# Layer 0 attention: ScalarE takes queries and keys out of the bank in one copy, GpSimd makes the two masked copies of the keys

**Profile.** The page is one execution under the profiler, slowest core; times in us unless marked ns, Lnnn a source line. Parts: engine busy times, 40 slices in busy tenths (PEclk is TensorE's granted clock), DMA queues, the critical chain, the costliest instruction groups (busy, mean ns, idle before and its releaser), DMA issues.

```text
span 1326.5 us, 26122 instructions
## 1 busy us (share of the span) xinstructions
PE 1192.9 (90%) x9810; PEld 880.4 (66%) x9810; DVE 854.9 (64%) x1609; ACT 652.6 (49%) x1186; POOL 415.2 (31%) x539
## 2 busy tenths in 40 slices
PE   7999968999998889998999999489999999677776
PEld 4566637777776478885666666378888888445454
DVE  1532117899996664453333333389999998599996
ACT  2222228889885223222333333167777777455454
POOL 1110022332330247700000000656665653155553
PEclk9899979999999989999999999689999999999999
DMA  7332144446650122201222222201011100000001
GB/s 255 106 134 89 72 163 146 137 128 202 208 160 2 48 100 104 100 1 48 87 88 88 88 88 76 68 25 34 25 34 33 34 26 1 1 13 28 28 25 36
DMA packets 64329, 103.86 MB, mean 78 GB/s; under 512 B 9104, under 2 KB 47680, under 8 KB 63696
## 3 DMA queue, kind: packets, MB, share of 16 engines
q1 hardware_dynamic: 50800, 58.14, 13.3%
q0 software_dynamic: 13408, 44.05, 10.5%
HBM read 60.22 MB, written 41.94 MB: 77 GB/s over the span
## 4 chain that ended last, share of the span: by engine, by line
PE 74%; DVE 10%; ACT 6%; issue 5%; POOL 2%; DMA 1%; SPq 1%; POOLq 0%; DVEq 0%; ACTq 0%
PE banks L973 9%; PE banks L802 7%; PE banks L983 5%; PE banks L810 5%; PE banks L760 4%; PE banks L844 4%; PE banks L831 4%; PE banks L634 4%; PE banks L625 3%; PE banks L819 2%; DVE fp L1732 2%; PE banks L657 2%; PE banks L908 2%; PE banks L906 2%; PE banks L907 2%
## 5 line engine op out<-in xcount | busy, mean ns | idle before, releaser
L1430 DVE TENSOR_REDUCE rmax<-banks 128x16 f32<-128x2048 f32 x64 | 146.6, 2291 | 57.6 <-PE banks L760 57.5
L503 POOL DMA_INDIRECT yrow<-placed_y,place x64 | 63.7, 995 | 289.6 <-DMA placed_y<-ey 273.7
L802 PE MATMUL banks<-ident,prob 128*128 128x128 f32 x1024 | 140.0, 280 | 15.3 <-ACT prob L1110 11.7
L1110 ACT COPY prob<-banks 128x512 f32<-128x512 f32 x256 | 138.0, 591 | 19.7 <-PE banks L802 19.2
L1437 DVE TENSOR_TENSOR prob<-banks,rmax 128x2048 f32<-128x2048 f32 x64 | 146.4, 2287 | 1.1
L973 PE MATMUL banks<-w_sb,exT 128*128 x288 | 137.3, 600 | 0.6 <-ACT exT L1232 0.6
L802 PEld LDWEIGHTS banks<-ident,prob 128*128 128x128 f32 x1024 | 112.9, 142 | 29.3 <-ACT prob L1110 18.8
L1137 ACT ACTIVATE prob<-prob 128x2048 f32<-128x2048 f32 x64 | 122.7, 1918 | 18.9 <-DVE prob L1437 18.9
L1667 DVE SCALAR_TENSOR_TENSOR eact<-etanh,banks 128x256 f32<-128x256 f32 x72 | 30.3, 421 | 135.2 <-ACT etanh L1244 135.2
L1025 PE MATMUL banks<-wgu_q,fxT 128*128 128x512 bf16 x256 | 67.7, 390 | 34.7 <-DVE fp L1732 33.4
L983 PEld LDWEIGHTS banks<-w_sb,ehT 128*128 128x128 f32 x288 | 54.6, 190 | 38.8 <-issue 35.0
(11 more groups left out here) (216 smaller groups left out, 2726.7 us busy)
## 6 DMA issues: line engine op xcount, KB each, us to landing
placed_x<-zeros SPq DMA_DIRECT2D x8, 1152.0 KB
ex<-placed_x SPq DMA_DIRECT2D x72, 128.0 KB, 2.1
placed_y<-ey SPq DMA_DIRECT2D x72, 128.0 KB, 1.7
qkv_table<-trec SPq DMA_DIRECT2D x16, 512.0 KB, 2.6
w_sb<-in_w SPq DMA_DIRECT2D x10, 512.0 KB, 4.4
wst<-in_w_gu POOLq DMA_DIRECT2D x4, 1024.0 KB, 6.1
out<-resid SPq DMA_DIRECT2D x32, 128.0 KB, 1.7
w_sb<-in_w SPq DMA_DIRECT2D x10, 256.0 KB, 4.8
```

The costliest lines, as they stand in the source:

```text
L503: pool.indirect_dma_start(yrow[:, b, c, :], None, placed_y, bass.IndirectOffsetOnAxis(ap=place[:, s, c:c + 1].bitcast(U32), axis=0))\
L802: mm = pe.transpose(PS[:, 4 + r % 2, c * P:(c + 1) * P], prob[:, b, 4 * r + c, :], ident[:])
L1110: nc.scalar.copy(prob[:, b, 4 * r:4 * r + 4, :].rearrange("p a n -> p (a n)"), PS[:, 4 + r % 2, :]).then_inc(a["pT"], 1)
L1430: dve.tensor_reduce(rmax[:], sc, AX.X, ALU.max).then_inc(a["rmax"], 1)
```

**Starting point.**

- median of 3 runs: 1328.84 us (1327.9 to 1329.53)
- the profiled execution's own time: 1328.43 us
- its span in the trace: 1326.5 us
- busy: PE, DVE, ACT, POOL: 1192.9 us (90%), 854.9 us (64%), 652.6 us (49%), 415.2 us (31%)
- from 360 to 400 us (40 us of layer 0 attention): PE, DVE, ACT, POOL: 37.71, 36.78, 34.56, 11.69 us

**Task.**

```python
def reference(x, ...):
    h = _L0_tok_ref(x, ...)        # codebook rows by token id, then a gelu MLP
    h = h + _L0_attn_ref(_layernorm(h, axis=-1), g_ln, Wq, Wkv, Wo)
    h = h + _L0_ffn_ref(_layernorm(h, axis=-1), ...)     # 8 routed experts (top 2), 2 shared
    h = h + _L1_attn_ref(_layernorm(h, axis=-1), ...)    # keys and values quantized
    h = h + _L1_ffn_ref(_layernorm(h, axis=-1), ...)
    return h

def _L0_attn_ref(x, g_ln, Wq, Wkv, Wo):                  # 32 sequences x 128 tokens x 256, 16 heads of 16
    xn = (x - mu) * jax.lax.rsqrt(var + EPS) * g_ln
    q = (xn @ Wq) ...
    k, v = jnp.split(xn @ Wkv, 2, axis=-1)
    dots = jnp.einsum('bhid,bhjd->bhij', q, k) * DH ** (-0.5)
    dots = jnp.where(causal, mask_value, dots)
    attn = jax.nn.softmax(dots, axis=-1)
    out = jnp.einsum('bhij,bhjd->bhid', attn, v)
    return out.transpose(0, 2, 1, 3).reshape(b, n, d) @ Wo
```

**Patch.** ScalarE copies all 512 columns of bank 6, queries and keys, into `qk_0` with one instruction, unscaled. `qk_0` lies in `mxT`, a tensor that the routing steps use behind the attention. GpSimd, at the head of each of its steps, makes the two masked copies of the keys from `qk_0`, with the factor 1/4 in the mask (`half_0`), where ScalarE had it in the queries. Matmuls read the queries from `qk_0`. TensorE may put new transposes into the bank once the one copy is done (`a["q"]`), where it waited for the keys before (`a["k"]`). GpSimd waits for `weights_ready` ahead of the attention, and the first `route_copy` that writes the other half of `mxT` waits for the last scores and keys.

```diff
--- before.py
+++ after.py
@@ -99,6 +99,7 @@
         minus_z = sb("minus_z", [P, 1])
         half = sb("half", [P, 2])
         half_s = sb("half_s", [P, 2])
+        half_0 = sb("half_0", [P, 2])
         gw = sb("gw", [P, KD, E])
         gbias = sb("gbias", [P, E])
         rank = sb("rank", [P, E])
@@ -159,6 +160,7 @@
                 oT = sb("oT", [P, KD, P], at=a_)
                 with ExitStack() as a0_:
                     record = sb("record", [P, RING, REC], at=a0_)
+                    qk_0 = mxT[:, 1].rearrange("p k n -> p (k n)").rearrange("p (b k n) -> p b k n", b=2, k=2 * KD)
                     logT = record[0:E, (SEQ - RING) % RING, :].rearrange("p (b n) -> p b n", b=2)
                 with ExitStack() as a1_:
                     stats = sb("stats", [P, 6], at=a1_)
@@ -468,7 +470,16 @@
             def attention(layer):
                 a = A[layer]
 
+                def record_keys(s, b):
+                    if has(s):
+                        seen(pool, a["q"], s)
+                        seen(pool, a["s_psum"], s - 2)
+                        for e in range(2):
+                            ins = pool.tensor_scalar(k_pair[:, b, :, e, :], qk_0[:, b, KD:, :], half_0[:, e:e + 1], 0.0, ALU.mult, ALU.add)
+                        ins.then_inc(a["k"], 1)
+
                 def step(s, b):
+                    record_keys(s + 2, b)
                     if layer == 0 and has(s + AHEAD):
                         if has(s + AHEAD - 2):
                             pool.wait_ge(gathered[(s + AHEAD) % 2], pair(s + AHEAD - 2) * 16 + 16)
@@ -530,6 +541,7 @@
                 else:
                     skewed(pool, quant_step, SEQ, 6, 0)
 
+            pool.wait_ge(weights_ready, 1)
             attention(0)
             pool.wait_ge(A[0]["y_psum"], SEQ)
             for e in range(NS):
@@ -757,7 +769,8 @@
                         for kb in range(KD):
                             for n in range(4):
                                 rows = slice(32 * n, 32 * n + 32)
-                                mm = pe.matmul(PS[:, n, kb * 2 * P:(kb + 1) * 2 * P], qT[rows, b, kb, :],
+                                q = qT[rows, b, kb, :] if layer else qk_0[rows, b, kb, :]
+                                mm = pe.matmul(PS[:, n, kb * 2 * P:(kb + 1) * 2 * P], q,
                                                k_pair[rows, b, kb].rearrange("p e k -> p (e k)"),
                                                start=False, stop=(kb == KD - 1), tile_position=(32 * n, 0))
                         mm.then_inc(a["s_psum"], 1)
@@ -765,7 +778,7 @@
                 def record_turn(s):
                     if has(s):
                         pe.wait_ge(gathered[s % 2], pair(s) * 16 + 16)
-                        seen(pe, a["k"], s - 1)
+                        seen(pe, a["q"], s - 1)
                         seen(pe, a["resid"], s - 6)
                         for k in range(2 * KD):
                             mm = pe.transpose(PS[:, 6, k * P:(k + 1) * P], record[:, s % RING, k * P:(k + 1) * P], ident[:])
@@ -837,7 +850,7 @@
                         seen(pe, a["oT"], s)
                         seen(pe, a["resid"], s - 1)
                         if layer == 0:
-                            seen(pe, a["k"], s + 5)
+                            seen(pe, a["q"], s + 5)
                         else:
                             seen(pe, a["pT"], s + 2, 4, 4)
                         for k in range(KD):
@@ -1114,11 +1127,8 @@
                         seen(act, a["qk_psum"], s)
                         seen(act, a["s_psum"], s - 2)
                         if layer == 0:
-                            nc.scalar.mul(qT[:, b].rearrange("p k n -> p (k n)"), PS[:, 6, 0:D], DH ** -0.5).then_inc(a["q"], 1)
-                            k = PS[:, 6, D:2 * D].rearrange("p (k n) -> p k n", k=KD)
-                            for e in range(2):
-                                ins = nc.scalar.mul(k_pair[:, b, :, e, :], k, half[:, e:e + 1])
-                            ins.then_inc(a["k"], 1)
+                            seen(act, a["k"], s - 2)
+                            nc.scalar.copy(qk_0[:, b].rearrange("p k n -> p (k n)"), PS[:, 6, :]).then_inc(a["q"], 1)
                         else:
                             for k in range(KD):
                                 ins = nc.scalar.activation(qT[:, b, k, :], PS[:, 6, k * P:(k + 1) * P], ACT.Identity,
@@ -1178,6 +1188,9 @@
 
             def route_copy(g):
                 if has(g, G):
+                    if g == 1:
+                        act.wait_ge(A[0]["s_psum"], SEQ)
+                        act.wait_ge(A[0]["k"], SEQ)
                     seen(act, M["log_psum"], g - 2, 1, 1, G)
                     for k in range(KD):
                         seen(act, M["xT_psum"], g, k + 1, KD, G)
@@ -1305,6 +1318,7 @@
                 dve.tensor_copy(column_b[:, c, :], column[:])
             dve.tensor_scalar(bq_scaled[:], bqk[:, 0:KD], DH ** -0.5, None, ALU.mult)
             dve.tensor_scalar(half_s[:], half[:], kvs[:, 0:1], None, ALU.mult)
+            dve.tensor_scalar(half_0[:], half[:], DH ** -0.5, None, ALU.mult)
             after_me(dve.reciprocal(kvinv[:], kvs[:]))
             dve.tensor_scalar(kbias[:], bqk[:, KD:2 * KD], kvinv[:, 0:1], kvz[:, 0:1], ALU.mult, ALU.add)
             dve.tensor_scalar(bv[:], bv[:], kvinv[:, 0:1], kvz[:, 0:1], ALU.mult, ALU.add)
```

**Predicted.** The prediction took the layer 0 loop through GpSimd's keys and record gather as the bound: 0.63 + 0.54 + 0.1 + 1.21 + 0.3 + 4.8 landing, 7.6 us a turn, 31 turns, 31.5 us later; 1360 us, range 1342 to 1384.

**After the run.** The edit cost 1.2% of the run time.

| | before | after |
|---|---|---|
| median | 1328.77 us (1327.9 to 1329.53, 4 runs) | 1344.94 us (1344.27 to 1346.35, 4 runs) |
| span of the profiled execution | 1326.5 us | 1343.7 us |

The ratio is 1.0125, 95% interval 1.011 to 1.014: slower by 16.2 us, which is about 1.2%, clear of the spread of the runs and under 2%.

What follows compares the result with a forecast made beforehand.

Steps and rivals of the forecast that it cites:

- ScalarE saves up to 0.46 us a sequence, hidden behind the wait: Layer 0 attention: one 512-column copy, 0.54 us, replaces three that held the bank from 338.86 to 339.86; saving hidden.
- The loop through GpSimd (transposes, copy, keys, issue, landing) bounds the step at 7.6 us a turn: Layer 0: GpSimd masks keys before issuing the next record's gather, which the next transposes wait for; 7.6 us a turn.
- The landing was taken as 4.8 us: Record gather's landing in the loop: 4.1 at least, 5.0 median before; 4.8 assumed as other traffic spreads over more time.
- The two key operations: GpSimd's key masking in each turn of the loop: 1.21 us for two operations of 0.607 each.
- Handover and issue: Two estimated terms of the loop: 0.1 us handover after ScalarE's copy, 0.3 us ahead of the gather's issue.
- transposes and copy: First terms of the loop: 0.63 us from record transposes to copy, then 0.54 us for ScalarE's copy.
- 31 turns of 7.6 us, 31.5 us more in all: Layer 0 record transposes: 31 turns from 188.7 add 235.6 us, ending at 424.3 instead of 392.8.
- The forecast's 6.58 us a sequence before the change: Average spacing of layer 0 record transposes in the kernel before: (392.8 - 188.7) / 31.
- these first gathers now go one behind the other: Start of layer 0 attention: even the first gathers, which ran ahead of the data before, are now issued serially.
- 1360 us and 0.91 for slower: Whole kernel: predicted time 1360 us, range 1342 to 1384, with chance 0.91 of being slower.
- the one that was given 0.03: Whole kernel: the outcome "same", given chance 0.03, beside faster 0.06 and slower 0.91.
- The strongest way to the other side, that the gather still lands in time, 1318 us: GpSimd starts sooner or landing is shorter; 0.46 us less in some 25 sequences gives 1318 us; faster had chance 0.06.

**Why the prediction was right, and where its sizes were off.**

**The main cause of the measured outcome is the place of the record gather in GpSimd's order.** The change puts GpSimd's key masking, which waits for ScalarE's copy of record s + 2, ahead of the gather of record s + 3 (s counts the steps of the attention loop, one sequence each). A gather that was free of the data becomes a link of a loop: record transposes, copy, keys, issue, landing, next transposes. With one wait added to the kernel before, and no work moved, it took 1344.4 us, the same as with the change (1344.9), against 1328.1. With the change made and the gathers put ahead of the keys it took 1320.7 us. So the order costs all of it, and more than the 16.2 us that show, since it also hides the 7.4 us that the same keys and copies gained over the kernel before once the gathers stood ahead of them.

**ScalarE saves up to 0.46 us a sequence, hidden behind the wait: right.** ScalarE's hold of the bank fell from 1.00 to 0.48 us. Once the gathers were ahead of the keys a steady step took 6.53 us instead of 6.82, that is 0.29 less. Of the 0.52 us not all is had: with the gathers ahead, VectorE's two passes over the scores (2.29 us each) and its small work fill the step; in one such turn that was read, it has no wait from 246.59 us to its next pass at 252.86, 6.27 us later. In the changed kernel as it is, nothing of it shows.

**The loop through GpSimd (transposes, copy, keys, issue, landing) bounds the step at 7.6 us a turn: right loop, too long.** The 26 turns behind the sixth record averaged 6.96 us, and TensorE waited for a gather in 31 of all 32 turns. One turn read in full took 6.69: 0.69 from transposes to copy, 0.69 to the keys, 1.09 to the gather's issue, 4.22 to the next transposes. Three terms were too large. The landing was taken as 4.8 us, for the reason that the same other traffic would be spread over more time; it took 4.18 in this turn and 4.4 in the median. What the traces show is that the late gather no longer has a transfer of SyncE, which loads weights and stores zeros in this stage, right behind it: before the change, gathers with one 0.5 to 0.6 us behind them landed after 5.4 to 7.7 us, those without after 4.1 to 4.4. The two key operations were taken from the same shape in layer 1, 0.607 us each, and took 0.48 (0.95 for both instead of 1.21). Handover and issue, two estimates of 0.4 in all with no row behind them, were 0.10 and 0.14. These three make 1.04 us of the turn; transposes and copy took 0.11 more than forecast, and 4.22 holds 0.04 behind the landing. That leaves the 0.89 us between the forecast's sum, 7.58, and 6.69.

**31 turns of 7.6 us, 31.5 us more in all: the start right by luck, the steady turns much too dear, and the sum twice too large.** 15.25 us were lost between the first and the last record transposes. In the first five distances a turn of 7.6 gives 38.0 us, and 38.1 were measured against 26.6 before: 11.5 us lost, as the forecast's length would have it. But the turns came to that length by other terms: TensorE still ran at its lower clock (granted 0.50), so that 1.20 us instead of 0.63 lay between transposes and copy in the first turn, and the third turn had a landing of 5.9; this made up for the keys and the other landings, which were shorter than forecast. In the 26 steady turns the forecast's length gives 197.6 us, 20.4 more than the 177.2 before, and 180.9 were measured, 3.7 more (6.96 a turn against 6.82), since the loop came out just longer than the chain that it replaced. So the whole miss lies in the length of the steady turn. The forecast's 6.58 us a sequence before the change was an average over both parts; apart they were 5.3 and 6.8 us.

At the start the kernel before had nothing else to wait for: it had five gathers out in 9.6 us and did its second record transposes 2.46 us behind the first; after the change, 7.45 us behind. The prediction said that these first gathers now go one behind the other, and that is the larger part of the loss. With three gathers issued ahead of the first keys and all else as changed, the kernel took 1331.1 us, 3.1 more than the kernel before instead of 16.2.

**1360 us and 0.91 for slower.** The measured 1344.9 us lies near the lower end of the range of 1342 to 1384. It is slower beyond its interval, but by about 1.2%; where "same" means within 2%, the outcome is the one that was given 0.03.

The Trainium skill, page "DMA: Bandwidth & Descriptors", section "Anatomy of one DMA — SWDGE (gpsimd) path", splits such a transfer into a fixed part of about 2.0 us and the bytes at 436 GB/s. By that, an estimate for the 512 KB of a record gather is 3.2 us. The trace has 4.18 us from the start of the issue in the turn read, 1.0 us more; GpSimd is busy with the issue for 0.98 of them, and 3.2 are left behind it. The median after the change, 4.4 us, lies 0.2 us above the 4.18, and the longest, 5.9, 1.7 above.

**The strongest way to the other side, that the gather still lands in time, 1318 us:** it didn't happen in the changed kernel. It is what the kernel does once GpSimd issues the gathers ahead of the keys, and the time, 1320.7 us, is near the figure given.

**What to carry to other kernels.**

Before work is moved to an engine that also issues transfers, write down what that engine waits for ahead of each issue. A wait for fresh data put ahead of a prefetch turns the prefetch depth into one, whatever the ring of buffers allows. Put the issue first and the work behind it; here that alone made 1344.9 us into 1320.7. And sum the first steps apart from the steady ones: a loop that hardly exceeds the old step still costs its full length at the start, where nothing else covers it.

**What the runs showed of the hardware that was not expected.**

GpSimd's masked copy of 128 x 256 numbers took 0.48 us with a pointer factor and an immediate summand (472 to 488 ns), and 0.61 us (552 to 730 ns) in layer 1 with two pointer operands and other work around it. Which of the two differences makes it wasn't tried. The gathers' median landing fell from 5.0 to 4.4 us when their order delayed them, both in the changed kernel and in the kernel before with only the wait added, while with the gathers ahead of the keys it was 4.9. What goes with it in the traces is a transfer of SyncE issued 0.5 to 0.6 us behind the gather: in the kernel before, the gathers with one landed after 5.4 to 7.7 us and those without after 4.1 to 4.4; with the gathers ahead of the keys, 5.6 to 8.5 and 4.1 to 4.6. In both kernels 14 of 27 had one. With only the wait added, some landings of 5.0 to 5.8 us have no such transfer that close behind them, so it isn't the only cause.
